# Recurrent attention with an expert feed-forward: another order of the work in the head

**Profiler page.** One profiled execution on the slowest core, in us unless ns is written; L12 is line 12 of the kernel. 1 busy time (PEld: TensorE's weight loads), 2 busy tenths in 40 slices (PEclk: granted clock), 3 DMA queues, 4 the chain that ended last, 5 costly groups with the idle time before them and its releaser, 6 DMA issues.

```text
span 845.5 us, 17332 instructions
## 1 busy us (share of the span) xinstructions
PE 787.2 (93%) x6412; PEld 679.1 (80%) x6412; DVE 544.2 (64%) x1027; ACT 498.9 (59%) x1149; POOL 415.0 (49%) x362
## 2 busy tenths in 40 slices
PE   7637999999999999999999999999999999999970
PEld 5526788888888888888888888888888888888860
DVE  6875775576565666666666675576656666566585
ACT  5693765665556655666466655665566655645432
POOL 7756554554354716463265626463355525480311
PEclk9765999999999999999999999999999999999995
DMA  8288898776567766676566757576576758671878
GB/s 276 91 281 241 292 353 194 164 202 184 164 148 188 170 206 147 169 198 194 153 150 192 182 173 160 163 191 204 164 157 190 187 165 224 168 164 30 236 244 250
DMA packets 137637, 160.85 MB, mean 190 GB/s; under 512 B 11856, under 2 KB 108624, under 8 KB 137552
## 3 DMA queue, kind: packets, MB, share of 16 engines
q1 hardware_dynamic: 124832, 142.91, 56.4%
q0 software_dynamic: 12288, 16.79, 12.3%
q10 hardware_dynamic: 432, 0.04, 0.0%
HBM read 117.48 MB, written 42.21 MB: 189 GB/s over the span
## 4 chain that ended last, share of the span: by engine, by line
PE 86%; POOL 3%; DMA 3%; SPq 2%; DVE 1%; ACT 1%; issue 1%; POOLq 0%
PE y_ps L1609 21%; PE g_ps L1580 21%; PE up_ps L1580 21%; PE m_ps L1469 5%; PE a_ps L1532 4%; PE o_ps L1568 3%; PE m_ps L1514 3%; PE m_ps L1487 2%; PE m_ps L1507 2%; PE o_ps L1557 1%; PE m_ps L1497 1%; DMA qk_dram<-qk_r 1%; DMA w_plain<-ffn_dram 1%; SPq L698 1%; POOL x_all L895 1%
## 5 line engine op out<-in xcount | busy, mean ns | idle before, releaser
L1609 PE MATMUL y_ps<-w_r,hid_r 128*128 128x256 f32 x1536 | 204.6, 282 | 0.7 <-DVE hid_r L1421 0.7
L1580 PE MATMUL up_ps<-xgt,w_r 128*128 128x512 f32 x768 | 205.2, 402 | 0.0
L1580 PE MATMUL g_ps<-xgt,w_r 128*128 128x512 f32 x768 | 201.5, 398 | 0.0
L1609 PEld LDWEIGHTS y_ps<-w_r,hid_r 128*128 128x128 f32 x1536 | 192.6, 190 | 1.9 <-DVE hid_r L1421 1.1
L1399 DVE SCALAR_TENSOR_TENSOR sg<-sg,g_ps 128x512 f32<-128x512 f32 x123 | 84.3, 686 | 161.6 <-ACT sg L1166 161.6
L858 POOL TENSOR_TENSOR w_r<-w_raw,w_r 128x768 fp32r<-128x768 f32 x64 | 122.8, 1918 | 105.4 <-ACT w_r L1080 105.0
L1580 PEld LDWEIGHTS up_ps<-xgt,w_r 128*128 128x128 f32 x768 | 138.4, 188 | 27.9
L1580 PEld LDWEIGHTS g_ps<-xgt,w_r 128*128 128x128 f32 x768 | 136.5, 190 | 23.4
L1166 ACT ACTIVATE sg<-g_ps 128x512 f32<-128x512 f32 x128 | 76.5, 598 | 117.5 <-PE g_ps L1580 117.5
L887 POOL DMA_INDIRECT ffn_dram<-y_sb,idx_all x64 | 103.6, 1619 | 72.1 <-DVE y_sb L1315 56.3
L853 POOL TENSOR_SCALAR_AFFINE_SELECT lb_row<-lb_row 128x1024 f32<-128x1024 f32 x62 | 76.0, 1236 | 77.3 <-DMA lb_row<-lb_tiles 77.3
(11 more groups left out here) (240 smaller groups left out, 1019.2 us busy)
## 6 DMA issues: line engine op xcount, KB each, us to landing
lb_row<-lb_tiles SPq DMA_DIRECT2D x62, 512.0 KB, 4.5
w_raw<-w_experts SPq DMA_DIRECT2D x64, 384.0 KB, 3.6
qk_dram<-qk_r SPq DMA_DIRECT2D x32, 512.0 KB, 4.3
k_st<-qk_dram SPq DMA_DIRECT2D x96, 128.0 KB, 3.7
arena<-qk_dram SPq DMA_DIRECT2D x192, 64.0 KB, 3.0
x_all<-x SPq DMA_DIRECT2D x8, 512.0 KB, 9.5
xn_dram<-x_all SPq DMA_DIRECT2D x8, 512.0 KB, 5.8
e_row<-lb_tiles SPq DMA_DIRECT2D x64, 64.0 KB
```

The lines of the kernel that those rows point to most:

```text
L1580: mm = pe.matmul(bank[:, :], w_r[:, m, a, at:at + P], xgt[:, b, k, half * 512:(half + 1) * 512], start=(j == 0 and k == 0), stop=(j == len ...
L1609: mm = pe.matmul(y_ps[:, j, :], hid_r[p][:, a, j * P:(j + 1) * P], w_r[:, m, b, DOWN:DOWN + D], start=(m == 0 and q == 0 and j % 2 == 0), ...
```

**Starting point.**

- median of 3 runs: 850.1 us (849.12 to 852.52)
- profiled execution, its own time: 847.27 us
- its span: 845.5 us
- busy: PE, DVE, ACT, POOL: 787.2, 544.2, 498.9, 415.0 us
- chain that ended last: PE 86%, POOL 3%, DMA 3%, queue 2%
- PE busy and granted clock, 40 to 60 us: 7.79 of 20 us, 0.66
- the same, 60 to 70 us: 5.91 of 10 us, 0.50
- the same, 70 to 80 us: 6.25 of 10 us, 0.67
- the same, 80 to 90 us: 8.49 of 10 us, 0.79
- the same, 90 to 100 us: 10.00 of 10 us, 1.00

**Computes.**

```python
xn = _layernorm(x)                                  # x: 8 x 512 x 256
# attention, 16 heads of 16, chunks of 128
q, k, v = silu(xn @ Wq.T), silu(xn @ Wk.T), xn @ Wv.T
lf = cumsum(log_sigmoid(xn @ Wf.T + delta))         # within a chunk
o = (q * exp(lf)) @ S + (tril(q @ k.T) * exp(lf_i - lf_j)) @ v
S = exp(tot) * S + (k * exp(tot - lf)).T @ v
s = rms_norm(o) * norm_weight @ Wo.T
# experts
affinity = softmax(xn @ gate_w.T)                   # per token, 8 experts
gating, idx = top_k(affinity over the tokens, 128)  # per batch and expert
x_in = xn[idx]
h = silu(x_in @ w_gate.T) * (x_in @ w_up.T)         # inner size 1024
out = zeros.at[idx].add(gating * (h @ w_down.T))
return x + s * silu(out)
```

**Patch.** The lists are turned in step 0 ahead of the first scores (before: behind them), and the first key transpose moves into the head. The tokens are turned in step 4 instead of step 6, each gather with a semaphore of its own, into both banks, and the first gate block takes its passes in another order. The first two weight blocks are split in steps 2 and 3 instead of 5 and 6. On the queue the last query part is stored ahead of the key load, all rows of the first batch come behind the second stacks, with the next two loads of logs behind them; the rows of the second batch are loaded in step 15 instead of 6; the zeros for the output of the experts go out from step 11 instead of 9. The weighing of the first batch's queries goes from step 5 to 7 (of the second from step 12 to 19), and normalising batches 4, 5 and 6 goes to other steps.

```diff
--- before.py
+++ after.py
@@ -463,7 +463,7 @@
     STEPS = HALVES * MI
     AHEAD = 8
 
-    XN_STORES = {3: 4, 5: 5, 8: 6, 10: 7}
+    XN_STORES = {3: 4, 7: 5, 8: 6, 10: 7}
 
     UNDER = {2: (0,), 3: (0, 1), 4: (2, 3), 5: (3, 4), 6: (5, 6), 7: (6, 7)}
     TS, XS = B * SB, E * STEPS
@@ -482,18 +482,18 @@
     EARLY = {TS + 4: ((0, range(TPB), False),), TS + 5: ((0, (), True), (1, (0, 1), False)),
              TS + 6: ((1, (2, 3), True),), TS + 7: ((2, range(TPB), False),)}
 
-    BESIDE_JOB = (3, 2, 2, 9, 0)
-
-
-    FIRST = [("k", 0, 0), ("k", 0, 1), ("q", 0, 0), ("q", 0, 1), ("v", 0, 0), ("v", 0, 1)]
+    BESIDE_JOB = (3, 2, 2, 4, 0, 5)
+
+
+    FIRST = [("k", 0, 0), ("k", 0, 1), ("q", 0, 0), ("q", 0, 1), ("v", 0, 0), ("v", 0, 1), ("kt", 0, 0)]
     AFTER_GATE = {0: ("kt", 0, 0), 1: ("v", 0, 1), 2: ("kt", 0, 1), 3: ("x", 0, 0), 4: ("t", 1, 0), 6: ("x", 0, 1), 7: ("kt", 0, 2),
                   8: ("t", 1, 1), 9: ("k", 1, 0), 10: ("k", 1, 1), 11: ("q", 1, 0), 12: ("q", 1, 1), 13: ("v", 1, 0),
                   14: ("x", 0, 2), 15: ("x", 0, 3)}
     AFTER_VALUES = {4: ("u", 0, 0), 8: ("u", 0, 1), 12: ("u", 0, 2)}
     AFTER_DOWN = {1: ("y", -1, 3), 5: ("y", 0, 0), 9: ("y", 0, 1), 14: ("y", 0, 2)}
     PLACES = {"gate": AFTER_GATE, "values": AFTER_VALUES, "down": AFTER_DOWN}
-    SPECIAL = {("gate", 1): None, ("gate", 3): None, ("down", 0): ("top", 0, 0), ("gate", 6): None,
-               ("down", 6): ("x", 0, 0), ("gate", 7): ("x", 0, 1), ("down", 7): ("kt", 0, 2)}
+    SPECIAL = {("gate", 0): ("top", 0, 0), ("gate", 1): None, ("gate", 3): None, ("down", 4): ("x", 0, 0),
+               ("gate", 5): ("x", 0, 1), ("gate", 6): None}
 
     def job_of(place, u):
         if (place, u) in SPECIAL:
@@ -628,6 +628,7 @@
         s_out, sq_added, sq_summed = pair("s_out"), sem("sq_added"), sem("sq_summed")
         zero_set, zeroed, base_set = sem("zero_set"), sem("zeroed"), sem("base_set")
         w_in, w_hi, w_lo = pair("w_in"), sem("w_hi"), sem("w_lo")
+        first_in = [sem(f"first_in{t}") for t in range(TPB)]
         gathered, x_hi, scattered, y_read = sem("gathered"), sem("x_hi"), sem("scattered"), sem("y_read")
         g_done, sg_done, t_done = sem("g_done"), sem("sg_done"), sem("t_done")
         up_done, h_done, hh_done, hl_done, dn_done = (sem("up_done"), sem("h_done"), sem("hh_done"),
@@ -639,7 +640,7 @@
 
         def block_of(u):
 
-            m = u % SB - 2 if u >= SB else u - 5
+            m = u % SB - 2 if u >= SB else u - 2 if u < 4 else u - 5 if u >= 7 else -1
             n = u // SB * MI + m
             return n if 0 <= m < MI and n < E * MI else None
 
@@ -661,11 +662,11 @@
                                      xn_dram[b * N:(b + 1) * N, k * P:(k + 1) * P].rearrange("(t p) n -> p t n", p=P))\
                           .then_inc(xt_in[b % 2], 16)
 
-                def load_rows(b, halves=range(KD)):
+                def load_rows(b):
                     if b >= 1:
                         sp.wait_ge(qs_done, b)
                         sp.wait_ge(tot_set, b)
-                    for kk in halves:
+                    for kk in range(KD):
                         for c in range(TPB):
                             sp.dma_start(e_row[:, kk, c * P:(c + 1) * P],
                                          lb_tiles[b * TPB + c, kk * HH:(kk + 1) * HH, :].unsqueeze(1)
@@ -770,14 +771,15 @@
                 store_xn(2)
                 for n in range(2):
                     sp.wait_ge(qk_out[n], 16)
+                store_part(0, 3)
                 load_keys(0)
-                store_part(0, 3)
-                load_rows(0, [0])
                 store_xn(3)
                 load_stacks(0)
+                store_lb(1)
                 load_stacks(1)
-                load_rows(0, [1])
-                store_lb(1)
+                load_rows(0)
+                for n in range(4, 6):
+                    load_lb(n)
 
                 for u in range(LAST):
                     b, at = u // SB, u % SB
@@ -785,15 +787,17 @@
                         store_xn(XN_STORES[u])
                     if u == AHEAD + 1:
                         sp.wait_ge(zero_set, 1)
-                    if AHEAD + 1 <= u < AHEAD + 1 + B // 2:
-                        for n in range(2 * (u - AHEAD - 1), 2 * (u - AHEAD - 1) + 2):
+                    if AHEAD + 3 <= u < AHEAD + 3 + B // 2:
+                        for n in range(2 * (u - AHEAD - 3), 2 * (u - AHEAD - 3) + 2):
                             sp.dma_start(zero_rows[:, n * TPB * D:(n + 1) * TPB * D],
                                          y_sb[:, :, :].rearrange("p t d -> p (t d)")).then_inc(zeroed, 16)
-                    if u >= 1 and block_of(u - 1) is not None and block_of(u - 1) + 2 < E * MI:
+                    if u >= 1 and block_of(u - 1) is not None and u > 4 and block_of(u - 1) + 2 < E * MI:
                         load_weights(block_of(u - 1) + 2)
+                    if u in (6, 7):
+                        load_weights(u - 4)
                     if at == 2 and b >= 1 and b + 1 < B:
                         load_x(b + 1)
-                    if at == 6 and b + 1 < B:
+                    if at == 6 and 1 <= b < B - 1:
                         load_rows(b + 1)
                     if u == TS - SB + 2:
                         sp.wait_ge(m_done, order["v", B - 1, 1] + 1)
@@ -805,6 +809,8 @@
                         load_stacks(u // NG + 1)
                     if at == SB - 2 and b + 1 < B:
                         load_stacks((b + 1) * TPB)
+                    if u == SB - 1:
+                        load_rows(1)
                     if u % NG == 3 and u >= 7 and (u - 7) // NG < NT:
                         store_s((u - 7) // NG)
                     if u == TS:
@@ -826,8 +832,6 @@
                         sp.wait_ge(av_done, NT)
                         for n in range(F_EARLY, B):
                             fetch_x(n)
-                    if u in (0, 2):
-                        load_lb(u // 2 + 4)
                     if u >= FREE and u % 2 == 0 and (u + 4) // 2 < 2 * NT:
                         load_lb((u + 4) // 2)
                 for n in range(F_EARLY - 1):
@@ -872,7 +876,7 @@
                         pool.indirect_dma_start(
                             out=xg[:, t, :], out_offset=None, in_=xn_dram[0:(half + 1) * TPB * N, :],
                             in_offset=bass.IndirectOffsetOnAxis(ap=idx_all[:, e, b:b + 1], axis=0))\
-                            .then_inc(gathered, 16)
+                            .then_inc(first_in[t] if (e, half) == (0, 0) else gathered, 16)
 
                 def scatter(n):
                     e, half = n // HALVES, n % HALVES
@@ -984,7 +988,7 @@
                         gather(u // SB, 1)
                     if block_of(u) is not None:
                         low(block_of(u))
-                    if u == 5:
+                    if u == 6:
                         scaled(6)
                 scatter(2 * E - 1)
                 for t in range(TPB):
@@ -1070,6 +1074,8 @@
                 def weights(n):
                     e, m = n // MI, n % MI
                     act.wait_ge(w_in[n % 2], 16 * (n // 2 + 1))
+                    if n < 2:
+                        act.wait_ge(e_done, FREE)
                     if n == 1:
                         act.wait_ge(d_out, 32)
                     if n in UNDER:
@@ -1173,9 +1179,9 @@
                         decays(u + DECS)
                     if FREE - 1 <= u < TS - 1:
                         decays(u + 1)
-                    if u in (2, 4):
-                        scaled(3 + u // 2)
-                    if u == 3:
+                    if u == 5:
+                        scaled(5)
+                    if u == 7:
                         rows(0)
                     if first:
                         split(first)
@@ -1188,7 +1194,11 @@
                         act.activation(hid_r[n % 2][:, HI, :], up_ps[n % 2][:, :], ACT.Copy).then_inc(hh_done, 1)
                     if block_of(u) is not None:
                         weights(block_of(u))
-                    if u % SB == 10 and u // SB + 1 < B:
+                    if u == 2:
+                        scaled(4)
+                    if u == SB + 2:
+                        rows(1)
+                    if u >= SB and u % SB == 10 and u // SB + 1 < B:
                         rows(u // SB + 1)
                     if second:
                         evacuate(second)
@@ -1218,6 +1228,8 @@
                                                  op0=ALU.add, op1=ALU.mult).then_inc(m_read, 1)
                     elif kind == "kt":
                         dve.wait_ge(m_done, n + 1)
+                        if n < len(FIRST):
+                            dve.wait_ge(m_read, n)
                         if b % 2 == 0 and b <= 2 and m == 0:
                             dve.wait_ge(a_step[b // 2], A_STEPS)
                         dve.scalar_tensor_tensor(
@@ -1287,11 +1299,14 @@
                             dve.wait_ge(qk_hi, n + 1)
```

(41 more changed lines are left out.)

**After the run.** About level: a run takes 0.32% less time than it did.

The changed kernel takes 848.25 us (median of 20 runs, 845.13 to 850.61) where the kernel before takes 850.59 us (median of 20). The ratio is 0.9968, interval 0.9958 to 0.9979: 2.3 us off, where 5.8 us were forecast.

A forecast was written before the change was run, and what follows sets the result against it. TensorE was taken to bound the kernel from step 9 on; the first gate block 6.5 us sooner, less 1.3 us (with some overlap) for the low clock, gave 5.5 to 6 us saved: 844.3 us, range 840 to 849.

The forecast's parts named there:

- the step from the first gate block to the time: From head to whole kernel: the first gate block's 6.5 us, less the clock's give-back, become 5.5 to 6 us saved.
- the head up to the first gate block: Before step 9: lists turned at about 59.4 us, gathers at 62.2, 4.3 sooner, first gate block at 74.5, 6.5 sooner.
- One reason given on the way: In the head: the last query part's store goes out some 3.5 us sooner, behind fewer bytes, so scores start at 61 to 62.
- what lies behind the head: From step 9 on: TensorE bounds the kernel, with 86% of the chain of waits on it.
- The step that failed: At the head's end: whatever makes the second gate block, at 89.21 us, earlier should shift everything behind it; savings summed at the first.
- the mark to read: Start of the first expert's second gate block, 89.21 us before the change, from which the head's cost is read.
- first of two ways to a slower end: In the first steps: query rows, now behind the second stacks, keep TensorE waiting until 88 or 89, 850 us; within 0.5% had 0.25.
- The second way: In the first steps: weight blocks 2 and 3 keep TensorE waiting until 88 or 89, 850 us; within 0.5% had 0.25.
- The term of the clock: At the first up block: probably still at the low clock, giving back 1.3 us less some overlap.

**Why the prediction was too large.**

5.8 us were forecast and 2.3 came. That 848.25 us lies inside the stated range, 840 to 849, speaks for the width of the range and not for the working: the step from the first gate block to the time failed.

**What it had right: the head up to the first gate block.** The forecast was that the lists, turned ahead of the first scores, would start the gathers 4.3 us sooner, and the first gate block would start at 74.5 us instead of 80.97. The trace shows the lists turned at 58.84 us, the gathers 5.2 us sooner and the first gate block at 73.14, 7.8 us sooner. The first scores started at 61.55 us, within the forecast 61 to 62. One reason given on the way was wrong: the last query part went out 3.7 us sooner with fewer bytes ahead of it on the queue, but its store took 8.74 us for 6.89. And what lies behind the head was rightly taken as fixed: in eight traced kernels the time from the third gate block to the end differs by 1.6 us at most.

**The step that failed: that the second gate block, and all behind it, would shift with the first.** The forecast named the start of the second gate block as the mark to read, and then summed only to the first, less about a microsecond for the clock. The stretch between the two, 8.24 us before, was taken as fixed. It became 14.34 us in the trace after, so 6.1 of the 7.8 us were lost there. The profile of before had shown that the two don't hang together: in its chain of waits the second gate block came from ScalarE's activation for the first one, at 86.34 us, and this from the decays of group 8 (exponentials of the masked logs) at 84.36, from GpSimd's mask at 83.27 and from 5.8 us of normalising ahead of that. The gathers and the first gate block, at 80.97, were on no piece of it; most of the time that the change took from them was slack. A run shows how little the first gate block's start counts: with the loads of weight blocks 2 and 3 and of two logs moved ahead on the queue, the gathers landed late and the first gate block started at 78.31 us, 5.2 us later than in the changed kernel, but the second followed without a wait, at 85.56 for 87.48, and the kernel took 844.86 us, 0.9929 of the kernel before.

**The main cause: ScalarE takes the first gate block's activation behind the split of weight block 2, and the change doesn't bring that block's load forward.** The split stands in step 7 of ScalarE's order, the activation in step 8. The load was issued at 77.57 us before and is issued at 77.92 after, behind the third stacks (the parts of keys and queries that come back for the scores) on the queue; it landed at 85.6 and lands at 83.6. The other wait in front of the activation, that of the decays for GpSimd's mask, ends 7.3 us sooner, at 77.08 for 84.36, as the mask now comes ahead of the normalising. So ScalarE is idle another 4.11 us for the load alone, and the activation of a gate block that starts at 73.14 comes at 84.41: 1.9 us sooner than before, with the second gate block 1.7 us sooner. Three runs show it, the third most plainly:

- With only the loads of weight blocks 2 and 3 moved ahead of the third stacks, the second gate block started 2.7 us sooner (84.82 for 87.48) and the kernel took 845.88 us for 848.25 (the intervals of the two ratios, 0.9935 to 0.9969 and 0.9958 to 0.9979, overlap).
- With only the exponential of the rows (the logs by which the queries are weighed) moved ahead on ScalarE, the wait of 4.01 us for the weighed queries went, and the second gate block stayed at 87.72: TensorE's wait for the split tokens, which come behind the weights, grew from 2.87 to 6.99 us. So the rows, moved back on the queue, which the prediction had named first of two ways to a slower end, cost nothing while the weights are later. The second way that it named, weight blocks 2 and 3, was the one that came true, with the second gate block at 87.48.
- With no transfer moved, but on ScalarE the rows' exponential ahead and the weight split and the decays of group 8 behind the first activation, the activation came at 76.51 us, and the kernel took 843.73 us, 0.9928 of the kernel before (interval 0.9912 to 0.9945) where the change alone has 0.9968. That is about the gain that was forecast, 0.9932. How much of it belongs to the split and how much to the decays no run shows.

**The term of the clock was misplaced.** About 1.3 us was put down for a first up block at the low clock. The first gate and up blocks ran at the full clock (1.55 and 1.64 us, granted clock 1.00 in 70 to 80 us), and the up block had taken 1.64 us in the kernel before too; the waits behind them left TensorE idle, the granted clock fell to 0.68 in 80 to 90 us, and the second gate block took 2.76 us for 1.56. From the second to the third gate block this cost 1.4 us (7.93 for 6.55). The Trainium skill's page "TensorE: Matmul & The Clock Gate" says in Part 1 that the throttled state is the default and that activity releases it. The trace agrees, with 2.76 us at 1.2 GHz behind the idle time and 1.56 us at 2.4 GHz for the same six products where TensorE had been busy.

**What lies behind the main cause.** The transfers of 60 to 85 us are nearly a bound themselves, as far as two runs show it. With the weight loads and the rows' exponential moved ahead and the decays behind the first activation, the weight load, issued 5.2 us sooner, came only 3.6 us sooner, the third stacks then held TensorE for 1.48 us, and the kernel took 846.05 us. With no transfer moved and the split and the decays behind the activation, the third stacks held TensorE for 3.93 us. So ScalarE's order alone doesn't give all of the 7.8 us.

**What stays open.** A second, smaller loss shows in the changed kernel's trace: its lead of 0.6 us at the ninth gate block (131.55 for 132.14) is gone at the tenth (138.58 for 138.54). TensorE pauses 0.37 us there while ScalarE waits as in this line of the waits (total us, times, longest):

```profile
ACT sg L1172 <- remote: 4.3, 1, 4.3
```

The profile calls what it waited for only remote. Three of the six other changed kernels show such a wait (4.0 to 4.3 us) and three don't, and no run was made to test it.

**What to carry to other kernels.**

Before a path is priced, follow the chain of waits back from the mark behind which all engines run in step, and see that the work to be shortened is on it; then list, for each engine up to that mark, what stands ahead in its order and waits for a transfer that the change doesn't move. Work for a later step (here a weight split) belongs behind what the next engine is waiting for. An early start is worth only as much as the transfers of the steps behind it are early too: moving one load ahead on a busy queue can make another late.

**What the runs showed of the hardware.**

- Two transfers of 512 KB, issued on the queue ahead of the rows while the gathers of GpSimd were in flight, made the last gather take 7.3 us from issue to landing for 3.4, and held TensorE's token transposes for 2.42 us at the last one.
- A weight load of 384 KB took 5.7 us to land in the changed kernel, 8.0 us in the kernel before, issued at nearly the same time, and, issued 5.2 us sooner ahead of the third stacks, came only 3.6 us sooner. So the time to land of one and the same load on a busy queue is no constant; the DMA engines' busy share was 0.85 and 0.99 in the two stretches of 10 us from 70 us on in the changed kernel.
- Waits of 4.01 and 2.87 us in the head cost more than themselves: the gate block behind them ran at the low clock, 2.76 us for 1.56.
